# Decoder block on eight cores: the core's own half addressed through a register instead of selected by products

## The edit

The core's half is turned into an integer (VectorE, in chunk 2) and read into a register on VectorE and on GpSimd. Slices of `xb` and `act_s` that start at half * 2 chunks are then operands of the instructions that use the own half. The products with `own`, the two sums, the tile `x1_parts` and three semaphores are gone. `x1_own` is first written by the sums of x1 and the expert's result.

```diff
--- before.py
+++ after.py
@@ -293,8 +293,8 @@
        "o_lo_done", "x1_var_done", "x1_root_done", "x1_done"]
 
     + ["weight_columns", "ratio_done", "root_done", "columns_done", "x_scaled", "w0_scaled", "w_scaled", "max_done", "scale_done", "v_scaled", "row_inv_done", "rounded",
-       "vector_rounded", "clipped", "early_v_scaled", "a_max_done", "a_scale_done", "a_row_inv_done", "a_rounded", "late_v_rounded", "a_clipped", "h_silu_done", "a_done", "last_a_done", "a_own_begun",
-       "x1_own_a", "x1_own_done", "x2_sum_done", "x2_sums_too", "x2_var_done", "x2_root_done", "x2p_done",
+       "vector_rounded", "clipped", "early_v_scaled", "a_max_done", "a_scale_done", "a_row_inv_done", "a_rounded", "late_v_rounded", "a_clipped", "h_silu_done", "a_done", "last_a_done",
+       "own_half_set", "x2_sum_done", "x2_sums_too", "x2_var_done", "x2_root_done", "x2p_done",
        "x2_done"]
 
     + ["x2T_hi_done", "h_done", "h_hi_done", "h_lo_done", "last_lo_done", "joined", "square_done",
@@ -318,7 +318,7 @@
         top = max(region(tiles, top) for tiles in lives)
 
     regions([("ident_ones", [P, 2, P], F32), ("ident16", [P, P], F16), ("tab", [P, TABLE_W - 2 * P], F32),
-             ("biases", [P, 4], F32), ("own", [P, 2], F32), ("scratch", [P, 2], F32), ("out_shift", [P, 1], F32),
+             ("biases", [P, 4], F32), ("own", [P, 2], F32), ("own_half", [P, 1], I32), ("scratch", [P, 2], F32), ("out_shift", [P, 1], F32),
              ("scale16", [P, GU_COLS + DN_COLS], F16), ("scale_cols", [P, GU_COLS + DN_COLS], F32),
              ("ratio_cols", [P, GU_COLS + DN_COLS], F32), ("rms_col", [P, NK], F32),
              ("rms", [P, 2, NC], F32), ("stats", [P, NC, 6], F32), ("mv", [P, NC, 2], F32), ("ln", [P, 2, NC], F32),
@@ -344,7 +344,7 @@
     regions([("kd", [P, E], F32)], [("x_row", [P, E], F32)])
 
     regions([("q_hi", [P, NG, HG, P], F32R), ("q_lo", [P, NG, HG, P], F32R)],
-            [("x1_parts", [P, 2, NO, E], F32), ("x2", [P, NO, E], F32), ("x2p", [P, NO, E], F32)])
+            [("x2", [P, NO, E], F32), ("x2p", [P, NO, E], F32)])
     regions([("kT_hi", [P, NG, P], F32R), ("kT_lo", [P, NG, P], F32R), ("qdT", [P, NG, P], F32)],
             [("silu", [P, 3, OWN], F32), ("h", [P, 3, OWN], F32)])
     regions([("masked", [P, NG, HG, P], F32)], [("signs", [P, BATCH, 2, GROUP16], U16)],
@@ -736,6 +736,10 @@
                 .then_inc(s["kv_done"], 1)
 
 
+    pool.wait_ge(s["own_half_set"], 1)
+    half = nc.gpsimd.value_load(m["own_half"][0:1, 0:1], min_val=0, max_val=1)
+    own_x1 = m["xb"][:, bass.ds(half * NO, NO), :]
+
     wait_drained(pool, "w_row", 0)
     for c in range(1, NC):
         nc.gpsimd.tensor_tensor(m["w"][:, c, :], m["w"][:, c, :], m["w_row"][:, :], ALU.mult).then_inc(s["w_scaled"], 1)
@@ -743,34 +747,18 @@
     wait_drained(pool, "x_row", 0)
     for c in range(NC):
         nc.gpsimd.tensor_tensor(m["act_s"][:, c, :], m["xb"][:, c, :], m["x_row"][:, :], ALU.mult).then_inc(s["x_scaled"], 1)
-
-    pool.wait_ge(s["own_in"], 16)
-    own = m["own"]
-    for half in range(2):
-        nc.gpsimd.tensor_tensor(m["x1_parts"][:, half], m["xb"][:, half * NO:(half + 1) * NO, :],
-                                own[:, half:half + 1].unsqueeze(2).broadcast_to([P, NO, E]), ALU.mult)\
-            .then_inc(s["x1_own_a"], 1)
 
     for c in range(NC - 1):
         pool.wait_ge(s["h_silu_done"], c + 1)
         nc.gpsimd.tensor_tensor(m["act_s"][:, c, 0:HALF], m["act_s"][:, c, 0:HALF], m["act_s"][:, c, HALF:E], ALU.mult)\
             .then_inc(s["a_done"], 1)
-    for c in range(NO):
-        pool.wait_ge(s["a_done"], c + 1)
-        nc.gpsimd.tensor_tensor(m["a_own"][:, c, :], m["act_s"][:, c, 0:HALF], own[:, 0:1].broadcast_to([P, HALF]),
-                                ALU.mult).then_inc(s["a_own_begun"], 1)
-
     wait_drained(pool, "v_row", 0)
     nc.gpsimd.tensor_tensor(m["v"][:, NC // 2:, :], m["v"][:, NC // 2:, :],
                             m["v_row"][:, :].unsqueeze(1).broadcast_to([P, NC // 2, HALF]), ALU.mult)\
         .then_inc(s["v_scaled"], 1)
-    pool.wait_ge(s["x1_own_a"], 2)
-    nc.gpsimd.tensor_tensor(m["x1_own"][:, :, :], m["x1_parts"][:, 0], m["x1_parts"][:, 1], ALU.add)\
-        .then_inc(s["x1_own_done"], 1)
-
     for c in range(NO):
         wait_drained(pool, f"ey{c}", 0)
-        nc.gpsimd.tensor_tensor(m["x1_own"][:, c, 0:HALF], m["x1_own"][:, c, 0:HALF], m["act_s"][:, c, 0:HALF], ALU.add)\
+        nc.gpsimd.tensor_tensor(m["x1_own"][:, c, 0:HALF], own_x1[:, c, 0:HALF], m["act_s"][:, c, 0:HALF], ALU.add)\
             .then_inc(s["x2_sum_done"], 1)
 
 
@@ -932,6 +920,8 @@
             decode_values(n)
         if n == 2:
             column_ratios()
+            dve.wait_ge(s["own_in"], 16)
+            nc.vector.tensor_scalar(m["own_half"][:, :], m["own"][:, 1:2], 1.0, None, ALU.mult).then_inc(s["own_half_set"], 1)
         attention_lo(n)
         if n < 2:
             decode_signs(n)
@@ -986,7 +976,9 @@
     residual_of(NC - 1)
 
 
-    act_s, xb, w, v, own = m["act_s"], m["xb"], m["w"], m["v"], m["own"]
+    act_s, xb, w, v = m["act_s"], m["xb"], m["w"], m["v"]
+    dve.wait_ge(s["own_half_set"], 1)
+    own_half = nc.vector.value_load(m["own_half"][0:1, 0:1], min_val=0, max_val=1)
 
     def weights_max(layer):
 
@@ -1156,18 +1148,13 @@
     smoothing_ratio(1)
     smoothing(1)
 
-    dve.wait_ge(s["a_own_begun"], NO)
     dve.wait_ge(s["a_done"], NC - 1)
     dve.wait_ge(s["last_a_done"], 1)
-    a_own = m["a_own"]
-    for c in range(NO):
-        step = nc.vector.scalar_tensor_tensor(a_own[:, c, :], act_s[:, NO + c, 0:HALF], own[:, 1:2], a_own[:, c, :],
-                                              ALU.mult, ALU.add)
-    then_wait(step)
+    a_own, own_a = m["a_own"], act_s[:, bass.ds(own_half * NO, NO), 0:HALF]
     a_rows, half = m["a_rows"], NC // 2
     of_a, of_v, of_late_v = slice(0, NO), slice(NO, NO + half), slice(NO + half, NO + NC)
     wait_full(dve, "a_row", 0)
-    nc.vector.tensor_tensor(a_own[:, :, :], a_own[:, :, :],
+    nc.vector.tensor_tensor(a_own[:, :, :], own_a,
                             bank("a_row", 0)[:, 0:HALF].unsqueeze(1).broadcast_to([P, NO, HALF]), ALU.mult)\
         .then_inc(drain("a_row", 0), 1)
     wait_drained(dve, "v_row", 0)
@@ -1200,13 +1187,13 @@
     nc.vector.tensor_scalar(m["q2T"][:, 0:KH, HALF:E], bank("vq1", 0)[:, :].rearrange("p (k t) -> p k t", k=KH), -ROUND, None,
                             ALU.add).then_inc(drain("vq1", 0), 1)
     wait_drained(dve, "v_scale", 0)
-    dve.wait_ge(s["x1_own_done"], 1)
+    own_x1 = xb[:, bass.ds(own_half * NO, NO), :]
     x1_own, stats, mv = m["x1_own"], m["stats"], m["mv"]
     for c in range(NO):
         scaled(f"ey{c}", c, a_rows[:, 1, c:c + 1], m["scale_row"][:, :]).then_inc(drain(f"ey{c}", 0), 1)
     for c in range(NO):
         wait_drained(dve, f"ey{c}", 0)
-        nc.vector.tensor_tensor(x1_own[:, c, HALF:E], x1_own[:, c, HALF:E], act_s[:, c, HALF:E], ALU.add)\
+        nc.vector.tensor_tensor(x1_own[:, c, HALF:E], own_x1[:, c, HALF:E], act_s[:, c, HALF:E], ALU.add)\
             .then_inc(s["x2_sums_too"], 1)
     for c in range(NO):
         dve.wait_ge(s["x2_sum_done"], c + 1)
```

## What the kernel has to compute

```python
x = _layernorm(x + attention(x, Wq, Wk, Wv, Wo, rms_w))              # x1, [4, 512, 512]
x = _layernorm(x + experts(x, w_gate_up, w_down))                    # x2, one int8-quantised expert per batch element
x = _layernorm(x + ffn(x, fp4 gate_up, fp4 down))                    # h = silu(gate) * up; y / rms(y)

def _smooth_quant_linear(x, w):
    s = jnp.sqrt(jnp.maximum(amax_x, EPS) / jnp.maximum(amax_w, EPS))  # maxima over all 512 tokens
    xs, ws = x / s, w * s
    x_scale = jnp.max(jnp.abs(xs), axis=-1, keepdims=True) / QMAX      # per token
    w_scale = jnp.max(jnp.abs(ws), axis=-1, keepdims=True) / QMAX
    x_q, w_q = jnp.clip(jnp.round(xs / x_scale)), jnp.clip(jnp.round(ws / w_scale))
    return x_q @ w_q.T * x_scale * w_scale.T

def _expert_forward(xe, guw, dw):
    gate, up = jnp.split(_smooth_quant_linear(xe, guw), 2, axis=-1)
    a = jax.nn.silu(gate) * up                                         # inner activations, [512, 256]
    return _smooth_quant_linear(a, dw)
```

## Where the time went without the edit

| | |
|---|---|
| time, median of 3 runs | 191.94 us (190.72 to 192.06) |
| span of the profiled execution (slowest core) | 188.6 us |
| PE busy | 159.2 us (84%) |
| DVE busy | 151.0 us (80%) |
| ACT busy | 111.0 us (59%) |
| POOL busy | 64.2 us (34%) |
| chain that ended last | PE 53%, DVE 27%, DMA 7%, ACT 4%, POOL 2% |
| mean granted TensorE clock, die 0 / die 1 | 0.981 / 0.982 |

### One profiled run, no edit

How to read it: one execution, slowest core, us unless ns; L and a number is a source line. 1 busy time by engine, 2 the same in 40 slices (tenths; PEclk the granted TensorE clock), 3 DMA queues, 4 the chain that set the end, 5 groups by cost and what they waited for, 6 DMA issues and landing times.

```text
span 188.6 us, 3146 instructions; the slowest of 8 cores (183.5 to 188.6 us)
## 1 busy us (share of the span) xinstructions
PE 159.2 (84%) x1097; PEld 125.0 (66%) x1097; DVE 151.0 (80%) x303; ACT 111.0 (59%) x226; POOL 64.2 (34%) x83
## 2 busy tenths in 40 slices
PE   0495999799999999998997868898688999999820
PEld 0372788588788988885886335454445999999610
DVE  0352979988788694999998999889787989997663
ACT  3444586046415473353156877586779987867852
POOL 7000727930773028200000899348030043321100
PEclk9999699999999999999999999999999999999995
DMA  5999993000000210303000000000000000000002
GB/s 103 292 221 298 303 327 139 2 0 0 5 2 0 58 56 0 111 3 111 0 0 3 0 2 0 0 3 0 0 3 0 0 0 5 0 0 5 0 0 111
DMA packets 3615, 10.21 MB, mean 54 GB/s; under 512 B 912, under 2 KB 1040, under 8 KB 3344
## 3 DMA queue, kind: packets, MB, share of 16 engines
q1 hardware_dynamic: 3456, 9.88, 17.5%
q10 hardware_dynamic: 144, 0.13, 0.4%
HBM read 9.48 MB, written 0.52 MB: 53 GB/s over the span
## 4 chain that ended last, share of the span: by engine, by line
PE 53%; DVE 27%; DMA 7%; ACT 4%; issue 3%; SPq 2%; POOL 2%; DVEq 0%
PE ps L1672 12%; PE ps L1367 12%; DMA raw<-in_wv 7%; PE ps L1656 6%; PE ps L1500 3%; DVE q_lo L895 3%; PE ps L1544 2%; PE ps L1397 2%; PE ps L1380 2%; DVE rows L1031 2%; SPq L372 2%; PE ps L1506 2%; DVE masked L912 2%; DVE wo_lo L801 2%; PE ps L1485 2%
## 5 line engine op out<-in xcount | busy, mean ns | idle before, releaser
L702 POOL TENSOR_TENSOR rot<-qkv,tab 128x128 f32<-128x128 f32 x28 | 14.6, 552 | 40.0 <-ACT qkv L469 35.9
L1367 PE MATMUL ps<-wqkv_hi,xT_hi 128*128 128x512 f32 x48 | 21.6, 450 | 4.7 <-ACT wqkv_hi L453 3.3
L1672 PE MATMUL ps<-x2T_hi,gu 128*128 128x256 f32 x88 | 22.4, 292 | 0.2 <-ACT x2T_hi L631 0.2
L1672 PE MATMUL ps<-x2T_lo,gu 128*128 128x256 f32 x88 | 21.7, 282 | 0.0
L640 ACT ACTIVATE ps<-ps,ratio_cols 128x256 f32<-128x256 f32 x49 | 19.3, 451 | 4.0 <-PE ps L1672 3.8
L1367 PE MATMUL ps<-wqkv_lo,xT_hi 128*128 128x512 f32 x48 | 20.2, 420 | 0.0
L1367 PE MATMUL ps<-wqkv_hi,xT_lo 128*128 128x512 f32 x48 | 18.6, 418 | 0.0
L475 ACT ACTIVATE gu<-ps 128x512 fp32r<-128x512 f32 x22 | 12.1, 597 | 10.3 <-PE ps L1380 10.3
L779 POOL TENSOR_TENSOR h_lo<-h,h_hi 128x256 fp32r<-128x256 f32 x10 | 7.6, 782 | 28.3 <-DVE h_hi L1253 28.3
L1672 PEld LDWEIGHTS ps<-x2T_hi,gu 128*128 128x128 f32 x88 | 16.6, 191 | 0.9 <-issue 0.4
L1672 PEld LDWEIGHTS ps<-x2T_lo,gu 128*128 128x128 f32 x88 | 16.6, 191 | 0.0
(11 more groups left out here) (197 smaller groups left out, 411.7 us busy)
## 6 DMA issues: line engine op xcount, KB each, us to landing
xb<-in_x SPq DMA_DIRECT2D x4, 256.0 KB, 15.6
raw<-in_wq SPq DMA_DIRECT2D x2, 512.0 KB, 7.1
raw<-in_wk SPq DMA_DIRECT2D x2, 512.0 KB, 10.1
raw<-in_wv SPq DMA_DIRECT2D x2, 512.0 KB, 13.0
wo_raw<-in_wo SPq DMA_DIRECT2D x1, 1024.0 KB, 16.8
mask<-in_masks SPq DMA_DIRECT2D x1, 1024.0 KB, 18.9
w<-in_w SPq DMA_DIRECT2D x2, 512.0 KB, 3.9
gu_words<-in_gu_words SPq DMA_DIRECT2D x1, 704.0 KB, 15.6
```

What stands on the lines that cost most here:

```text
L702: nc.gpsimd.tensor_tensor(rot[:, i], x, f, ALU.mult).then_inc(s["rot_a"], 1)
L1367: last = nc.tensor.matmul(bank(u, n)[:, :], x[:, k, :], w[:, k, :], start=(ks[0] == 0 and at == 0), stop=(ks[-1] == NK - 1 and at == len(o ...
L1672: step = nc.tensor.matmul(bank(kind, it, k)[:, 0:OWN], m["gu"][:, it if kind == "gate" else NI + it, k * P:(k + 1) * P], part[:, k, :], st ...
```

## On the chip

Run time went down by 1.5%.

| | before | changed |
|---|---|---|
| time, median of 20 runs each | 191.51 us | 189.97 us |
| ratio changed / before, by the medians of all 20 runs | | 0.992 |
| ratio changed / before, by the runs near the fastest | | 0.985 (0.981 to 0.989) |
| span of the profiled execution (slowest core) | 188.6 us | 189.1 us |
| first masking product of chunk 0 to the last VectorE instruction | 151.2 us on six cores, 152.6 on two | 150.0 us on all eight |

A forecast was written before the change was run, and what follows sets the result against it. The prediction took VectorE's chain of small steps to set most of the time between 99 and 140 us. Its terms summed as 191.94 - 1.95 + 1.2 + 0.4 = 191.6 us, range 190.0 to 193.4.

The forecast's parts named there:

- the price of the register: Reading the half right before VectorE's column maximum costs 1.2 us; the integer step and address arithmetic cost 0.4 us.
- what the forecast said of GpSimd: Between 99 and 140 us, the GpSimd work taken away is off the chain itself but holds VectorE up.
- Products of x1 taken away: At 114.16 to 118.27 us, a VectorE rounding falls from 2.05 to 0.48 us; 0.8 us of that counts.
- The sum of x1's halves taken away: At 129.08 to 131.88 us, two VectorE scale steps beside it lose their 1.20 us length; 0.8 us won.
- The two selecting steps of the inner activations: 0.88 us leaves VectorE, but the row multiplied with comes some 0.5 us after they start; 0.35 us counts.
- the stall would be paid in full: Before the column maximum at 99.07 us VectorE has almost no slack, so all 1.2 us of the read is paid.
- The way to a slower kernel: Read stalls VectorE 2 us or more, register-addressed instructions cost some 0.3 us more each, gain at 118 us swallowed: 193.5 us.

## Looking back

### Why the prediction was wrong

The prediction was no change that matters: 1.95 us won, 1.6 paid, from 191.94 to 191.6 us, with 190.0 as the lower end of its range. The measured time is 189.97 us, and the gain 1.5 us by the medians of 20 runs each (191.51 to 189.97 us), a ratio of 0.992. On the trace the gain is 1.2 us: between VectorE's first masking product in attention and its last instruction 151.2 us became 150.0, on all cores but the two of the kernel before whose clock fell.

The step that failed is the price of the register. It was put at 1.6 us and measured 1.05, so that the forecast left almost nothing of a gain that was there. What the forecast said of GpSimd, that it holds VectorE up though it is off the chain, was right.

**The main cause.** GpSimd's work on x1, which held no one up by its result, held VectorE up by running beside it. A VectorE rounding of 128x512 from SBUF to SBUF took 2.05 us beside the selecting product and 0.48 us without it; two scale steps of 128x2 took 1.20 us beside the sum and 0.28 without. With the products and the sum put back as dead work in the changed kernel, the same steps took 2.05 and 1.20 us again and the stretch grew by 2.09 us. With the same two products moved to a time when VectorE's instructions of 128x512 have one operand in PSUM each, the stretch did not change (150.0 us). So it is the overlap, not the amount of work; for the sum only the putting back shows it. The Trainium skill, page SBUF — State Buffer, section Who interferes with whom, says that VectorE in a 2-port mode, which tensor_scalar can enter, and GpSimd contend for a shared pair of ports and that "Whoever issues first gets the shared pair for the whole instruction"; the trace agrees, as the long steps end 0.1 to 0.3 us after the GpSimd instruction does. It also says that tensor_reduce never contends on this chip; here one took 0.67 us beside the product, as elsewhere.

**The direction of each term was right, the sizes were not.** Point by point:

- Products of x1 taken away: forecast 0.8 us, measured 1.10. VectorE's whole 1.5 us arrived at the first scaled hidden chunk, and only 0.39 us was lost behind it. The forecast took TensorE's idle time of 0.81 us before one group of transposes as the most that could be won. That start came 1.33 us behind the transposes before it instead of 2.30, so 0.97 us, and the other 0.13 us came just ahead of it and behind it.
- The sum of x1's halves taken away: forecast 0.8 us, measured 0.92, and 0.06 more at the last sums. The mechanism was right and the size nearly so.
- The two selecting steps of the inner activations: forecast 0.35 us of their 0.88, measured 0.17 when they were put back. VectorE waits 0.76 us for TensorE's row of factors in their place. The forecast had this row come 0.5 us after the steps begin; it came about 0.7 us after (0.8 with the address arithmetic of the register).
- The register: forecast 1.2 us for the load and 0.4 for the integer and the addresses, measured 1.05 together: 0.98 when the half was fixed in the program (0.83 ahead of the column maximum, 0.15 for the rest), and 0.07 for the integer step, by which the section that holds it grew between the two traces. This is the term that failed most. It had no row behind it and was bounded by 2 us; the load itself takes 0.54 us and its arithmetic and check 0.26. The Trainium skill, page DMA: Bandwidth & Descriptors, section Latency and other measured facts, gives about 600 ns as the floor of a `tensor_load`, the name under which the trace has this load; the 536 ns measured here lie a little below it, and the measurement decides.

That the stall would be paid in full, since VectorE has no slack there, was right: taking it away gave back all of it. The way to a slower kernel that the prediction feared, 2 us for the read and 0.3 us for each register address, is far from the 0.83 us and 0.06 to 0.12 us that were measured. With the measured sizes the sum is 2.09 (products and sum, with 0.06 us at the last sums) + 0.17 - 0.98 - 0.07 = 1.2 us won, which is the difference of the traces. The forecast sum was 0.35 us won: 0.55 us too much was put on the register, the products were put 0.3 us too low and the sum 0.2, and the selecting steps 0.2 too high. Together these make up about half of the 1.6 us by which 191.6 missed. Another 0.4 us comes from the starting point: the forecast started from 191.94 us, the median of 3 runs, and the 20 runs gave 191.51. The rest, 0.3 us, is not explained.

**What stays open.** The medians show 1.5 us and the trace 1.2. The difference lies within the noise of the medians, whose own difference is known to 1.0 to 2.6 us; there may still be something behind it. In the kernel before, TensorE waited 1.38 us in one place and its clock then fell to 1.2 GHz on two of eight cores, which cost them 1.4 us; the changed kernel waits 0.47 us there and shows no fall. Filling the wait in the kernel before, with matmuls that only keep the clock up, took the falls out of its trace, but the time shows no clear gain (ratio 0.997, 0.993 to 1.001), and opening it to 1.3 us in the changed kernel brought no fall. Core starts that scatter by 5 us and more hide a difference of 0.3 us. So this part is not explained.

### What to carry to other kernels

Work on GpSimd that nobody waits for is not free when it overlaps with VectorE instructions that work in SBUF alone (here roundings and scale steps of two columns, by the traces products with both inputs in SBUF too, but not row maxima): look in the timeline for a VectorE instruction whose duration is far above that of its twin (2.05 against 0.48 us) and for what GpSimd runs beside it. Take such work away, or put it beside VectorE instructions with a PSUM operand. A value that is only known at run time was cheaper here as an address than as a mask, but its read stalled VectorE by about 0.8 us. Putting the read where that engine waits anyway should save this; it was not tried here.

### What the runs showed of the hardware

- VectorE's register load took 535 to 543 ns on the eight cores (GpSimd's 492 to 501), 228 ns of register arithmetic and a 35 ns range check followed, and none of it overlapped with the next instruction. A register in the address of an operand cost little after that: 0.12 us around two sums, and 0.11 us at a third instruction, where a longer instruction behind it absorbed it.
- Even a tiny SBUF-to-SBUF instruction can be held: two scale steps of 128x2 took 1.20 us beside a GpSimd sum of 2.8 us. A scale step of 128x1 beside the products took 0.14 us, its usual time, and a row maximum over 128x512 took its usual 0.67.
- A product of two SBUF operands seems to be held as well, though no run tried it: v times v_row, 128x512, took 1.53 us when it began 0.29 us after a GpSimd product of 1.27 us, while w times w_row, of the same size and begun 0.04 us before GpSimd's, took 0.69.
- The clock's fall was not the same on all cores: behind a wait of 1.38 us, equal on every core, it came on 2 of 8 cores in one kernel and on 3 of 8 in another, the one with products and sum put back.
